# First layer's edges: ten of every 28 edge columns added by TensorE through one-hots into PSUM, eighteen by GpSimd

## The chip, the cores and the metric

The kernel runs on one core of a Trainium2 chip. A core has five engines that each run their own instruction list and meet only at semaphores: TensorE (PE in the profile, its weight loads PEld), VectorE (DVE), ScalarE (ACT), GpSimd (POOL) and SyncE (SP), which here only issues transfers. On-chip memory is SBUF with 128 partitions, and PSUM with eight banks of 512 fp32 words per partition, into which TensorE writes. The metric is the device time of one execution in microseconds; lower is better.

## The reference, cut to what matters

Four layers of a graph network over 3125 nodes, 128 features and 100000 edges, sorted by `dst`. Only the first layer's edge part is touched:

```python
# called with edge_row = src, edge_col = dst, edge_val = edge_weight
msgs = edge_val[:, None] * x[edge_col]
agg = jax.ops.segment_sum(msgs, edge_row, num_segments=N)
ul = jax.nn.relu(_lin(agg, W1w, W1b) + _lin(x, U1w, U1b))
rl = jax.nn.relu(_lin(agg, W2w, W2b) + _lin(x, U2w, U2b))
```

So each edge reads the row of its `dst` node, weighs it, and adds it to the row of its `src` node. `src` is in no order: the additions are a scatter-add of 100000 rows into 3125.

## The kernel before

The edges lie in 128 lanes (partitions) of 784 consecutive edges each. One "column" is the edge with the same number in every lane: 128 edges. A loop of 28 turns (`TURNS`) takes 28 columns (`BODY`) each. The stage is `layer0_edges`, lines 441 to 630; its node part is `layer0_nodes` from line 667, and `setup_phase` before it prepares indices, weights and zeroed tables.

In a turn the work goes in four units of seven columns (`SEVEN`). All engines' lists are written by hand, in the same order, and semaphores with counts hold them together:

- SyncE loads half-turns of node rows (`xr`), which only have a row where a node's segment starts.
- VectorE carries rows along the lane (line 565, one instruction per column, each waits for the one ahead), so that every column has its row.
- ScalarE weighs each column (line 624) into `xv`.
- Two edges of one column may have the same `src`, and one scatter must not add to one row twice. So TensorE spreads the sources over the lanes (line 599, seven 128x128 products), VectorE compares (line 570, `eq`), TensorE sums the rows of equal sources (line 608), and ScalarE copies the sums out to `rows` (line 630). With three wide and three small instructions (lines 576 to 586) VectorE marks all but the first edge of each source, which go to spare rows of the table.
- GpSimd issues one scatter-add to DRAM per column (line 533), into one of four tables in turn (`TABS`); before each it waits until the last addition to that table has landed.

All rows and products are fp32. In `layer0_nodes` the four tables are loaded, added by VectorE (lines 890 to 892), transposed by TensorE (line 757, banks 0 and 1 in turn) and multiplied by weights.

The calls that the steps of the prediction touch, besides those: line 550 starts a turn on VectorE, lines 586 and 565 end one turn's naming and begin the next turn's carry; `setup_phase` has ScalarE's copies of transposed x (line 310) and the zeroing of the tables (line 316).

Of the kernel before, what the change touches and what calls it, by code (L numbers as in the profile page):

```python
# [7 lines left out]
I32 = mybir.dt.int32  # L8
# [20 lines left out]
SEVEN = 7  # L29
TABS = 4  # L30
# [6 lines left out]
HS = D + H1  # L37
BIG = 1e30
# [53 lines left out]
def allocate(nc, ctx):  # L92
# [40 lines left out]
    m.arena = sb("arena", [P, 35040])  # L133
    m.psum = ctx.enter_context(nc.psum_tensor("psum", [P, 8, 512], F32))

    m.seg_rows = dram("seg_rows", [EP + NP, D])
# [13 lines left out]
class Arena:  # L150
# [5 lines left out]
    def __call__(self, *shape, dt=F32):  # L156
        n = 1
        for s in shape:
            n *= s
        words = n if dt != BF16 else -(-n // 2)  # L160
        ap = self.m.arena[:, self.at:self.at + words]
        self.at += words
        assert self.at <= 35040, self.at
        if dt != F32:
            ap = ap.bitcast(dt)
        if len(shape) == 2:
            ap = ap.rearrange("p (a b) -> p a b", b=shape[1])
        if len(shape) == 3:
            ap = ap.rearrange("p (a b c) -> p a b c", b=shape[1], c=shape[2])
        return ap  # L170


def setup_phase(nc, m, I):

    with phase(nc, "setup_phase") as sem:
# [24 lines left out]
        w_nat = A(SLOTS, P)  # L200

# [11 lines left out]
        scattered = sem("x_scattered")  # L213
        ps = m.psum
# [5 lines left out]
        with nc.Block() as block:  # L220

            @block.gpsimd
            def _(eng):
# [24 lines left out]
                eng.wait_ge(const, 14)  # L248
                eng.memset(neutral[:, R1 - RH:R1 + D], -BIG).then_inc(const, 1)

                eng.wait_ge(l_x, 32)
# [9 lines left out]
            def _(eng):  # L261
                eng.wait_ge(fixed, 6)
                for tile, name, s in ((dst, "dst", l_dst), (m.src[:, 0:T], "src", l_edge),
# [9 lines left out]
                eng.wait_ge(const, 15)  # L273
# [5 lines left out]
                for rows, width in ((m.rows1, R1), (m.rows2, R2), (m.rows3, D)):  # L279
                    eng.dma_start(rows[EP + 1:EP + 1 + P, :], zeros[:, 0:width]).then_inc(zeroed, 16)  # L280

            @block.scalar
            def _(eng):
# [19 lines left out]

                for g in range(WGROUPS):
# [15 lines left out]
            def _(eng):  # L320
                eng.wait_ge(const, 15)
# [16 lines left out]
                eng.matmul(ps[:, 5, 0:P], whole.broadcast_to([P, P]), m.ident[:, :], start=True, stop=True).then_inc(whole_done, 1)  # L338
                eng.wait_ge(l_w, 16 * (len(TRANSPOSED) + 2))
# [15 lines left out]
            def _(eng):  # L355
# [15 lines left out]
                eng.wait_ge(const, 15)  # L371
# [51 lines left out]
                eng.wait_ge(l_edge, 16 * 9)  # L423
                step(eng.tensor_copy(same, m.src[:, 0:T]))
                step(eng.tensor_copy(typf, typ))
                step(eng.scalar_tensor_tensor(out=m.src_rel[:, 0:T], in0=same, scalar=float(REL), in1=typf, op0=ALU.mult, op1=ALU.add))
# [6 lines left out]

S_DEG = 7
# [3 lines left out]
SMALL = len(COLUMNS) + 1 + len(ROWS) + 1 + 5 + 1  # L438


def layer0_edges(nc, m, I):


    with phase(nc, "layer0_edges") as sem:
        A = Arena(m)
        xr = [A(HALF, D) for _ in range(2)]
        xv = [A(SEVEN, D) for _ in range(2)]
        eq = [A(SEVEN, P) for _ in range(2)]
        before = A(SEVEN, P)
        rows = [A(SEVEN, D) for _ in range(4)]  # L450
        idx = [A(SEVEN, dt=I32) for _ in range(4)]
# [4 lines left out]
        rank = A(SEVEN)  # L456
        ranks = A(SEVEN)
        ps = m.psum

        def spread_bank(u):  # L460
            return ps[:, 2 * (u % 2):2 * (u % 2) + 2, :].rearrange("p a (b c) -> p (a b) c", c=P)[:, 0:SEVEN, :]

        def sum_bank(u):
            return ps[:, 4 + 2 * (u % 2):6 + 2 * (u % 2), :].rearrange("p a (b c) -> p (a b) c", c=P)[:, 0:SEVEN, :]

        first = sem("lane_first_row")
        landed = [sem(f"x_rows_landed{h}") for h in range(2)]
        carried = sem("x_carried")
# [3 lines left out]
        sources = sem("sources_spread")  # L472
        eq_made = sem("eq_made")
        ranked = sem("ranks")
# [3 lines left out]
        UN = BODY // SEVEN  # L478
        RANK = 5

        zeros = A(T * 4)
        cleared = sem("zeros_set")
        dst_cleared = sem("dst_scores_cleared")
        unit_added = sem("units_added")

        with nc.Block() as block:

            @block.sync
            def _(eng):
                def load(h, t):  # L490
                    eng.dma_start(xr[h], lanes(m.seg_rows)[:, t, :]).then_inc(landed[h], 16)

                load(0, bass.ds(0, HALF))
                with eng.Fori(0, TURNS - 1) as i:
# [4 lines left out]

                    hold(eng, carried, i * BODY + HALF + 2)  # L500
                    hold(eng, weighed, i * BODY + HALF + 1)
                    load(0, bass.ds(i * BODY + BODY, HALF))
                hold(eng, carried, (TURNS - 1) * BODY + 2)
# [10 lines left out]
            def _(eng):  # L514
# [6 lines left out]
                with eng.Fori(0, TURNS) as i:  # L521
                    for u in range(UN):
                        eng.wait_ge(kept, i * UN + u + 3)
                        eng.wait_ge(ranked, (i * UN + u + 1) * RANK + 1)
                        for k in range(SEVEN):
                            s = u * SEVEN + k
                            j = s % TABS

                            hold(eng, added[j], 16 * (i * (BODY // TABS) + s // TABS) + 16)
                            if k == TABS - 1:  # L530

                                eng.nop().then_inc(unit_added, 1)
                            eng.indirect_dma_start(out=m.tabs[j], out_offset=bass.IndirectOffsetOnAxis(ap=idx[u][:, k:k + 1], axis=0),  # L533
                                                   in_=rows[u][:, k, :], in_offset=None, compute_op=ALU.add).then_inc(added[j], 16)
                for j in range(TABS):
                    eng.wait_ge(added[j], 16 + 16 * (TURNS * BODY // TABS))

            @block.vector
            def _(eng):
                eng.memset(zeros, 0.0).then_inc(cleared, 1)  # L540
                eng.engine_nop().then_inc(unit_added, UN)
                eng.engine_nop().then_inc(carried, 1)
                eng.engine_nop().then_inc(ranked, 1)
                eng.engine_nop().then_inc(eq_made, 2)
                eng.wait_ge(first, 16)
                with eng.Fori(0, TURNS) as i:

                    eng.wait_ge(carried, i * BODY + 1)
                    hold(eng, ranked, i * UN * RANK + 1)
# [5 lines left out]
                    for u in range(UN):  # L555
                        h = u // 2
                        if u % 2 == 0:
                            eng.wait_ge(landed[h], 16 * i + 16)

                        for k in range(SEVEN):  # L560
                            s = u * SEVEN + k
# [6 lines left out]
                        eng.wait_ge(sources, i * UN + u + 1)  # L568
                        eng.wait_ge(summed, i * UN + u + 1)
                        eng.tensor_tensor(eq[u % 2], spread_bank(u), spread(srcs[:, u * SEVEN:(u + 1) * SEVEN], 2, [P, SEVEN, P]),  # L570
                                          ALU.is_equal).then_inc(eq_made, 1)
                        eng.wait_ge(eq_made, i * UN + u + 3)
                        eng.wait_ge(ranked, (i * UN + u) * RANK + 1)

                        at = (i * UN + u) * RANK
                        eng.tensor_tensor(before, eq[u % 2], spread(m.lower[:, :], 1, [P, SEVEN, P]), ALU.mult).then_inc(ranked, 1)
                        eng.wait_ge(ranked, at + 2)
                        eng.tensor_reduce(rank, before, AX.X, ALU.add).then_inc(ranked, 1)
                        eng.wait_ge(ranked, at + 3)
                        eng.tensor_scalar(ranks, rank, 1.0, None, ALU.min).then_inc(ranked, 1)  # L580
                        eng.wait_ge(ranked, at + 4)
                        eng.tensor_tensor(ranks, ranks, to_spare[:, u * SEVEN:(u + 1) * SEVEN], ALU.mult).then_inc(ranked, 1)
                        eng.wait_ge(ranked, at + 5)

                        eng.wait_ge(unit_added, i * UN + u + 2)
# [1793 lines left out]
```

## Time and profile before

| | us |
|---|---|
| median of 3 runs | 5948.16 |
| lowest, highest | 5945.37, 5962.5 |
| profiled execution, first to last instruction | 5806.3 |
| of it the first layer's scatters, first to last start | 208.5 to 1736.7 |
| GpSimd busy, whole span | 4196.4 (72%) |
| VectorE busy | 3538.7 (61%) |
| ScalarE busy | 1519.4 (26%) |
| TensorE busy | 874.9 (15%) |

The span counts from the first to the last instruction on the core; the runs' time has 142 us more around it (5948.16 less 5806.3). Shares are averages over stages with different limits. A row of the timeline view has its start, its duration, the engine, the line, the operation and its tiles; "x7" merges seven instructions, and the bracket is the idle time ahead of it with what ended it. A fp32 matmul leaves two records in this trace: line 608 runs 784 times and has 1568 records.

### The profile page before, as it was taken

What the parts mean: (1) busy time and instruction counts of PE and PEld (TensorE: products, weight loads), DVE (VectorE), ACT (ScalarE), POOL (GpSimd) and SP (SyncE); (2) the same over time, 40 slices, a digit from 0 to 9 for tenths busy, and PEclk for the clock granted to TensorE, in tenths of its full rate; (3) what the DMA queues carried; (4) which work ended last, traced back from release to release, by engine and by line L of the source; (5) the groups of instructions that cost most, each with busy time, mean ns of one, the idle gap of its engine ahead of it and who ended that gap; (6) DMA issues with size and microseconds to landing.
All of it is one profiled execution on the core that took longest, in us unless ns stands there. A gap on an engine that the chain in (4) does not pass through costs nothing. (4 is left out here: it accounts for less than half of the span.)

```text
span 5806.3 us, 42204 instructions
## 1 busy us (share of the span) xinstructions
PE 874.9 (15%) x4882; PEld 740.8 (13%) x4882; DVE 3538.7 (61%) x7890; ACT 1519.4 (26%) x4753; POOL 4196.4 (72%) x3318
## 2 busy tenths in 40 slices
PE   2433433433416000000000200000000400000002
PEld 1433333333313000000000100000000200000001
DVE  9544444444425987888887666666666644444445
ACT  0222222222213487787774200000000200000000
POOL 0688888888872777777773588888888167777775
PEclk9766656656657555555555555555555655555556
DMA  9544444444454366666665355555554223333332
GB/s 388 123 72 65 65 72 66 65 72 65 65 88 126 125 242 218 231 244 238 234 222 192 126 173 170 178 166 174 173 171 163 64 82 99 97 95 99 99 93 78
DMA packets 303234, 810.08 MB, mean 140 GB/s; under 512 B 66421, under 2 KB 203653, under 8 KB 290978
## 3 DMA queue, kind: packets, MB, share of 16 engines
q0 software_dynamic: 207216, 273.88, 23.6%
q1 hardware_dynamic: 83266, 473.91, 21.6%
q10 hardware_dynamic: 12528, 60.37, 2.6%
q14 instruction: 215, 1.76, 0.1%
q8 instruction: 9, 0.15, 0.0%
HBM read 344.94 MB, written 462.98 MB: 139 GB/s over the span
## 5 line engine op out<-in xcount | busy, mean ns | idle before, releaser
L533 POOL DMA_INDIRECT tab<-arena x784 | 1280.1, 1633 | 263.7 <-issue 181.5
L1670 POOL DMA_INDIRECT arena<-table,arena x784 | 990.3, 1263 | 238.9 <-issue 238.9
L2122 POOL DMA_INDIRECT arena<-table,arena x784 | 806.4, 1029 | 352.8 <-issue 249.5
L1093 POOL DMA_INDIRECT arena<-table,arena x588 | 717.0, 1219 | 183.8 <-issue 178.0
L1139 ACT ACTIVATE arena<-arena 128x128 f32<-128x128 f32 x1974 | 597.0, 388 | 190.1 <-DVE arena L1247 185.6
L1247 DVE SCALAR_TENSOR_TENSOR arena<-arena 128x512 f32<-128x512 f32 x728 | 545.5, 749 | 10.8
L2154 DVE SCALAR_TENSOR_TENSOR arena<-edge_w,arena 128x128 f32<-128x128 f32 x784 | 210.8, 346 | 519.4 <-DMA arena<-table,arena 519.4
L624 ACT ACTIVATE arena<-arena 128x128 f32<-128x128 f32 x784 | 241.2, 388 | 948.1 <-DVE arena L565 948.1
L586 DVE TENSOR_TENSOR arena<-arena 128x7 int32<-128x7 f32 x112 | 18.8, 168 | 690.6 <-POOLq L70 690.3
L608 PE MATMUL psum<-arena 128*128 128x128 f32 x1568 | 329.7, 392 | 726.5 <-ACT arena L624 726.1
L608 PEld LDWEIGHTS psum<-arena 128*128 128x128 f32 x1568 | 301.4, 294 | 747.4 <-ACT arena L624 746.8
L1320 PE MATMUL psum<-ident,arena 128*128 128x128 f32 x15 | 3.7, 428 | 2525.5 <-DVEq L1348 2525.5
L1741 DVE TENSOR_TENSOR arena<-arena 128x1792 f32<-128x1792 f32 x56 | 113.4, 2025 | 361.8 <-DMA arena<-table,arena 254.4
L1320 PEld LDWEIGHTS psum<-ident,arena 128*128 128x128 f32 x15 | 2.7, 214 | 2526.0 <-DVEq L1348 2525.8
L599 PE MATMUL psum<-ident,arena 128*128 128x128 f32 x1568 | 264.3, 342 | 211.6 <-DVE arena L553 211.6
L2160 DVE SCALAR_TENSOR_TENSOR arena<-arena 128x128 f32<-128x128 f32 x784 | 278.6, 355 | 27.8
L565 DVE SCALAR_TENSOR_TENSOR arena<-arena 128x128 f32<-128x128 f32 x784 | 276.5, 353 | 29.5 <-DVE arena L553 5.6
L1769 DVE SCALAR_TENSOR_TENSOR arena<-arena 128x136 f32<-128x136 f32 x784 | 276.5, 353 | 16.7 <-DVE arena L1762 15.9
L2133 ACT ACTIVATE arena<-src 128x14 int32 x56 | 12.0, 214 | 1046.6 <-DMA arena<-table,arena 1046.6
L599 PEld LDWEIGHTS psum<-ident,arena 128*128 128x128 f32 x1568 | 257.0, 257 | 219.4 <-issue 219.3
L1732 DVE SCALAR_TENSOR_TENSOR arena<-arena 128x128 f32<-128x128 f32 x784 | 271.9, 347 | 7.3 <-DMA arena<-query,lane_first 6.2
L1093 POOL DMA_INDIRECT xT<-table,arena x196 | 225.3, 1149 | 59.7 <-issue 58.8
(372 smaller groups left out, 3303.4 us busy)
## 6 DMA issues: line engine op xcount, KB each, us to landing
rows<-arena SPq DMA_DIRECT2D x56, 3808.0 KB
arena<-seg_rows SPq DMA_DIRECT2D x112, 896.0 KB, 4.5
rows<-arena SPq DMA_DIRECT2D x56, 1008.0 KB, 4.2
seg_rows<-arena ACTq DMA_DIRECT2D x28, 1792.0 KB
rows<-arena SPq DMA_DIRECT2D x56, 896.0 KB, 4.0
arena<-table,arena POOLq DMA_INDIRECT x2156
tab<-arena POOLq DMA_INDIRECT x784, 3.4
table<-arena SPq DMA_DIRECT2D x25, 264.0 KB, 2.0
```

The source lines that it names most:

```text
L533: eng.indirect_dma_start(out=m.tabs[j], out_offset=bass.IndirectOffsetOnAxis(ap=idx[u][:, k:k + 1], axis=0), in_=rows[u][:, k, :], in_offs ...
L565: eng.scalar_tensor_tensor(out=xr[h][:, j, :], in0=prev, scalar=keeps[:, s:s + 1], in1=xr[h][:, j, :], op0=ALU.mult, op1=ALU.add).then_inc ...
L599: t = eng.matmul(spread_bank(u)[:, k, :], srcs[:, s:s + 1].broadcast_to([P, P]), m.ident[:, :], start=True, stop=True)
L608: t = eng.matmul(sum_bank(v)[:, k, :], eq[v % 2][:, k, :], xv[v % 2][:, k, :], start=True, stop=True)
L1093: eng.indirect_dma_start(out=feat[k][:, j, :], out_offset=None, in_=m.table1, in_offset=bass.IndirectOffsetOnAxis(ap=idx[k][:, j:j + 1], a ...
L1139: eng.activation(apart[:, t, r * D:(r + 1) * D], feat[k][:, t, 0:D], ACT.Copy, scale=hot[k % 2][:, t, r:r + 1]).then_inc(masked, 1)
L1247: v.put(eng.scalar_tensor_tensor(out=row[:, j, 0:SUM], in0=row[:, j - 1, 0:SUM] if j else old, scalar=keeps[h][:, j:j + 1], in1=apart[:, j ...
L1670: eng.indirect_dma_start(out=kv[k][:, j, :], out_offset=None, in_=m.table2, in_offset=bass.IndirectOffsetOnAxis(ap=idx[k][:, j:j + 1], axi ...
L1732: eng.scalar_tensor_tensor(out=q[k][:, j, :], in0=q[k][:, j - 1, :] if j else q[k - 1][:, HALF - 1, :], scalar=carry_keeps[k % 2][:, j:j + ...
L1769: v.put(eng.scalar_tensor_tensor(out=row[:, j, 0:MAX], in0=row[:, j - 1, 0:MAX] if j else old, scalar=keeps[h][:, j:j + 1], in1=row[:, j, ...
L2122: eng.indirect_dma_start(out=feat[h][:, j, :], out_offset=None, in_=m.table3, in_offset=bass.IndirectOffsetOnAxis(ap=idx[h][:, j:j + 1], a ...
L2160: v.then(eng.scalar_tensor_tensor(out=rows[h][:, j, :], in0=rows[h][:, j - 1, :] if j else rows[1 - h][:, HALF - 1, :], scalar=resets[:, s ...
```

## The change

Of each turn's 28 columns, 18 go the old way and 10 a new one. A half-turn of 14 columns is cut in 3, 2, 3, 2, 3, 1: threes are "grouped", the others "placed".

- **Placed columns.** VectorE makes a one-hot of the column's sources against all node numbers, 128x3125 fp32 (`hot`, five buffers). TensorE multiplies the weighed column (stationary) with the one-hot (moving), in seven products of 512 columns at most, into PSUM banks 0 to 6, which keep their sums for the whole stage.
- **Grouped columns.** The spreading of sources is gone from TensorE: `setup_phase` transposes `src` once and stores it in DRAM (`src_lanes`), and SyncE loads a half-turn's sources spread over all partitions (`keys`). VectorE compares; TensorE multiplies with a 129th column of powers of two that says which edge is first, in one bank, and VectorE names rows with two small instructions instead of five. GpSimd scatters as before, into three tables.
- **setup_phase.** ScalarE casts `src` to fp32, TensorE transposes it, ScalarE copies it out, SyncE stores it; these stand ahead of the weights' transposes. GpSimd writes the node numbers. One table less is zeroed.
- **layer0_edges** begins with seven matmuls of zeros that clear banks 0 to 6.
- **layer0_nodes** adds three tables, and TensorE adds the transposed sum onto banks 0 to 6 with a product against the identity in place of a transpose. The gates' products take other banks, so that they wait for other readers.

```diff
+GROUP = 3
+GROUPS = 6
+PER_HALF = GROUPS // 2
+POOLED = GROUP * GROUPS
+PLACED = BODY - POOLED
+HOTS = 5
+TABS = 3
```

In `setup_phase`, on ScalarE:

```diff
+                eng.activation(srcf, m.src[:, 0:T], ACT.Copy).then_inc(srcf_made, 1)
+                eng.wait_ge(src_done, 1)
+                for k, n in enumerate((4, T // SRCB - 4)):
+                    eng.activation(turned_src[0:SRCB, 4 * k:4 * k + n, :], ps[0:SRCB, 3 + k, 0:n * P].rearrange("p (a b) -> p a b", b=P),
+                                   ACT.Copy).then_inc(src_kept, 1)
```

In `layer0_edges`, GpSimd's loop:

```diff
+                    for g in range(GROUPS):
+                        eng.wait_ge(kept, i * GROUPS + g + 2)
+                        eng.wait_ge(ranked, (i * GROUPS + g + 1) * 2 + 1)
+                        for k in range(GROUP):
+                            hold(eng, added[k], 16 * (i * GROUPS + g) + 16)
```

VectorE's loop:

```diff
+                        for s in grouped(g) + placed(g):
...
                             eng.scalar_tensor_tensor(out=xr[h][:, j, :], in0=prev, scalar=keeps[:, s:s + 1], in1=xr[h][:, j, :],
                                                      op0=ALU.mult, op1=ALU.add).then_inc(carried, 1)
...
+                        eng.tensor_tensor(eq[g % 2], keys[h][:, g % PER_HALF, :].rearrange("p (k l) -> p k l", l=P),
+                                          spread(srcs[:, at:at + GROUP], 2, [P, GROUP, P]), ALU.is_equal).then_inc(eq_made, 1)
+                        for s in placed(g):
+                            eng.wait_ge(put, i * PLACED + n + 1)
+                            eng.tensor_scalar(hot[n % HOTS], m.node_ids, srcs[:, s:s + 1], None, ALU.is_equal).then_inc(hot_made, 1)
+                            n += 1
+                        if g:
+                            name_rows(i, g - 1)
+                    name_rows(i, GROUPS - 1)
```

TensorE's clearing and its loop:

```diff
+                for c, (_, w) in enumerate(CHUNKS):
+                    eng.matmul(ps[:, c, 0:w], zeros[:, 0:P], zeros[:, 0:w], start=True, stop=False, skip_group_check=True)
...
+                        for k in range(GROUP):
+                            t = eng.matmul(sums[:, k, 0:D + 1], eq[g % 2][:, k, :], xv[g % 2][:, k, 0:D + 1], start=True, stop=True)
+                        t.then_inc(summed, 1)
+                        for s in placed(g):
+                            eng.wait_ge(hot_made, i * PLACED + n + 1)
+                            eng.wait_ge(weighed, i * BODY + s + 2)
+                            for c, (lo, w) in enumerate(REALCH):
+                                t = eng.matmul(ps[:, c, 0:w], xp[n % HOTS], hot[n % HOTS][:, lo:lo + w], start=False, stop=False,
+                                               skip_group_check=True)
+                            t.then_inc(put, 1)
```

In `layer0_nodes`, TensorE's transposing of the sum and its gates:

```diff
-                        t = eng.transpose(ps[:, k % 2, n * P:(n + 1) * P], agg[0][:, b, :], m.ident[:, :])
+                        t = eng.matmul(ps[:, k, n * P:(n + 1) * P], agg[0][:, b, :], m.ident[:, :], start=False, stop=True,
+                                       skip_group_check=True)
...
+                    if k % 2:
+                        eng.wait_ge(r_made, k)
+                    elif k:
+                        eng.wait_ge(u_made, k - 1)
                     eng.matmul(u, w("L0_gnn_U1w"), m.xT[:, at:at + n], start=True, stop=False)
+                    eng.wait_ge(agg_k, k + 1)
```

TensorE's list inside a turn, before: seven products that spread a unit's sources (L599), then seven that sum the unit ahead of it (L608). `arena` is the SBUF area that all these tiles lie in.

```order
L591 ISA
L596 ISA
L599 MATMUL psum<-ident,arena 128x128 x7
L596 REGISTER_ALU
L599 MATMUL psum<-ident,arena 128x128 x7
L603 REGISTER_ALU
L604 ISA
L608 MATMUL psum<-arena 128x128 x7
L599 MATMUL psum<-ident,arena 128x128 x7
```

TensorE's list now, from the clearing of the banks to the second group: L681 sums a group, L687 places a column.

```order
L669 MATMUL psum<-arena 128x512 x6
L669 MATMUL psum<-arena 128x128
L673 UNCONDITIONAL_BRANCH
L673 ISA
L677 ISA
L679 REGISTER_ALU
L681 MATMUL psum<-arena 128x129 x3
L684 ISA
L685 REGISTER_ALU
L687 MATMUL psum<-arena 128x512 x6
L687 MATMUL psum<-arena 128x53
```

The 28 spreading products of a turn are gone, the 28 summing ones are 18 with 129 columns, and 70 products of the placed columns have come in, two columns behind each group but the third and sixth, which have one.

VectorE's list of one unit before, from the last carried column (L565) to the next unit's first:

```order
L565 SCALAR_TENSOR_TENSOR arena<-arena 128x128
L568 REGISTER_ALU
L570 TENSOR_TENSOR arena<-psum,arena 128x896
L572 REGISTER_ALU
L576 TENSOR_TENSOR arena<-arena,lower 128x896
L577 REGISTER_ALU
L578 TENSOR_REDUCE arena<-arena 128x7
L579 REGISTER_ALU
L580 TENSOR_SCALAR arena<-arena 128x7
L581 REGISTER_ALU
L582 TENSOR_TENSOR arena<-arena 128x7
```

VectorE's list of one group now, the second, from its last carried column (L648) to the third group's first; L622 and L627 name the rows of the group ahead:

```order
L648 SCALAR_TENSOR_TENSOR arena<-arena 128x128
L652 REGISTER_ALU
L654 TENSOR_TENSOR arena<-arena 128x384
L658 REGISTER_ALU
L659 TENSOR_SCALAR arena<-arena 128x3125
L658 REGISTER_ALU
L659 TENSOR_SCALAR arena<-arena 128x3125
L622 SCALAR_TENSOR_TENSOR arena<-arena 128x3
L624 REGISTER_ALU
L627 TENSOR_TENSOR arena<-arena 128x3
L647 REGISTER_ALU
L648 SCALAR_TENSOR_TENSOR arena<-arena 128x128
```

Three instructions of 896 elements per unit have given way to one of 384 per group, and one of 3125 per placed column stands ahead of the naming of rows. At a turn's end the naming of the sixth group stands ahead of the next turn's first carried column.

## Rows read from the trace of the kernel before

**Rows 1.** The page: its head, and the granted clock in 40 slices.
```profile
span 5806.3 us, 42204 instructions
...
PEclk9766656656657555555555555555555655555556
```
**Rows 2.** All instructions of line 533: shortest, median, longest ns, first and last start.
```profile
L533 POOL DMA_INDIRECT tab<-arena x784: 1548/1558/2381, 208.5 to 1736.7; - x196
...
DMA to landing us min/median/max: 3.2/3.4/17.8
```
**Rows 3.** Groups by line, 208 to 1738 us: busy us, mean ns | idle before.
```profile
L533 POOL DMA_INDIRECT tab<-arena x784 | 1280.1, 1633 | 263.7 <-issue 181.5 <-DMA tab<-arena 55.2 <-DVE arena L586 13.9
...
L565 DVE SCALAR_TENSOR_TENSOR arena<-arena 128x128 f32<-128x128 f32 x770 | 271.6, 353 | 28.8 <-DVE arena L553 5.4
...
L576 DVE TENSOR_TENSOR arena<-arena,lower 128x896 f32<-128x896 f32 x110 | 120.3, 1093 | 11.8
```
**Rows 4.** Timeline where one turn of the edge loop gives way to the next.
```profile
1025.36 0.92 ACT L630 ACTIVATE arena<-psum 128x896 f32<-128x896 f32 x1 [8.13 <-POOLq L70]
1025.38 0.17 DVE L586 TENSOR_TENSOR arena<-arena 128x7 int32<-128x7 f32 x1 [7.31 <-POOLq L70]
...
1026.14 0.55 DVE L550 COPY arena<-keep 128x28 f32 x1 [0.60 <-DVE arena L586]
...
1027.19 2.67 DVE L565 SCALAR_TENSOR_TENSOR arena<-arena 128x128 f32<-128x128 f32 x7 [0.20 <-DVE arena L553]
```
**Rows 5.** Timeline of TensorE in other stages where products follow without idle time.
```profile
1758.77 1.92 PE L767 MATMUL psum<-xT,wt 128*128 128x512 f32 x2
1760.48 1.44 PE L768 MATMUL psum<-xT,wt 128*128 128x512 f32 x2
...
1794.80 0.38 PE L778 MATMUL psum<-arena,wt 128*128 128x128 f32 x2
1795.02 0.39 PE L780 MATMUL psum<-arena,wt 128*128 128x128 f32 x2
...
4605.37 3.60 PE L1888 MATMUL psum<-arena,wt 128*128 128x512 f32 x8
4608.80 3.60 PE L1897 MATMUL psum<-arena,wt 128*128 128x512 f32 x8
```
**Rows 6.** Stretches: length, busy us of each engine, granted clock, DMA share, GB/s.
```profile
193.72:1738.30 1544.58, 580.51 (x3136) 551.88 (x3136) 716.45 (x1540) 337.24 (x923) 1280.87 (x786) 0.64 0.48 70
...
4605.00:4633.00 28.00, 28.00 (x68) 12.45 (x67) 15.08 (x13) 11.00 (x16) 0.00 (x0) 1.00 0.00 1
```
**Rows 7.** Setup's timeline, VectorE beside GpSimd's scatters, and line 580's durations.
```profile
147.71 0.97 DVE L409 TENSOR_TENSOR keep<-arena 128x783 f32<-128x783 f32 x1
149.68 0.63 DVE L414 TENSOR_SCALAR arena<-arena 128x784 f32<-128x784 f32 x1
154.21 1.85 POOL L255 DMA_INDIRECT seg_rows<-xN,start  x1 [0.30 <-issue]
154.90 4.30 DVE L429 TENSOR_SCALAR other_rel<-arena 128x784 bf16<-128x784 f32 x4
160.14 0.97 POOL L255 DMA_INDIRECT seg_rows<-xN,start  x1 [0.30 <-issue]
...
L580 DVE TENSOR_SCALAR arena<-arena x112: 170/244/476, 201.2 to 1680.3; 128x7 f32<-128x7 f32 x112
```
**Rows 8.** The stage's two neighbours: setup's end and the node part.
```profile
tab<-arena ACTq DMA_DIRECT2D x4, 1600.0 KB, 12.4
...
164.01 0.27 ACT L310 ACTIVATE xT<-psum 128x128 f32<-128x128 f32 x1
...
189.35 2.67 DVE L540 MEMSET arena<- 128x3136 f32 x1 [29.82 <-PEq L590]
...
1771.22 0.60 PE L757 MATMUL psum<-ident,arena 128*128 128x128 f32 x4
1771.26 0.69 DVE L890 TENSOR_TENSOR arena<-arena 128x512 f32<-128x512 f32 x1 [1.47 <-DMA arena<-tab]
```

More of the change, by code:

```diff
@@ L438, with grouped, placed, through @@
 SMALL = len(COLUMNS) + 1 + len(ROWS) + 1 + 5 + 1
+def grouped(g):
+    first = (g // PER_HALF) * HALF + 5 * (g % PER_HALF)
+    return list(range(first, first + GROUP))
+def placed(g):
+    last = grouped(g)[-1]
+    return [s for s in (last + 1, last + 2) if s // HALF == last // HALF]
+def through(g):
+    return (placed(g) or grouped(g))[-1] + 1
 def layer0_edges(nc, m, I):
@@ L446, in layer0_edges @@
         xr = [A(HALF, D) for _ in range(2)]
[L447 to L451, printed above, removed]
+        xv = [A(GROUP, SLOT) for _ in range(2)]
+        xp = [A(D) for _ in range(HOTS)]
+        keys = [A(PER_HALF, GROUP * P) for _ in range(2)]
+        eq = [A(GROUP, P) for _ in range(2)]
+        rows = [A(GROUP, SLOT) for _ in range(GROUPS)]
+        idx = [A(GROUP, dt=I32) for _ in range(GROUPS)]
+        hot = [A(N) for _ in range(HOTS)]
         srcs = A(BODY)
@@ L455, in layer0_edges @@
         to_spare = A(BODY)
-        rank = A(SEVEN)
-        ranks = A(SEVEN)
+        order_floor = A(1)
+        repeat = A(GROUP)
+        zeros = A(T * 4)
+        assert A.at <= ARENA - N
         ps = m.psum
[L460 to L464, printed above, removed]
+        sums = ps[:, 7, 0:GROUP * SLOT].rearrange("p (k c) -> p k c", c=SLOT)
         first = sem("lane_first_row")
         landed = [sem(f"x_rows_landed{h}") for h in range(2)]
+        keys_in = [sem(f"keys_landed{h}") for h in range(2)]
         carried = sem("x_carried")
@@ L521, in _ @@
                 with eng.Fori(0, TURNS) as i:
[L522 to L534, printed above, removed]
+                    for g in range(GROUPS):
[3 more added lines that the diff above has]
+                            hold(eng, added[k], 16 * (i * GROUPS + g) + 16)
+                            if k == GROUP - 1:
+                                eng.nop().then_inc(group_added, 1)
+                            eng.indirect_dma_start(out=m.tabs[k], out_offset=bass.IndirectOffsetOnAxis(ap=idx[g][:, k:k + 1], axis=0),
+                                                   in_=rows[g][:, k, 0:D], in_offset=None, compute_op=ALU.add).then_inc(added[k], 16)
                 for j in range(TABS):
-                    eng.wait_ge(added[j], 16 + 16 * (TURNS * BODY // TABS))
+                    eng.wait_ge(added[j], 16 + 16 * TURNS * GROUPS)
             @block.vector
@@ L575, in _ @@
[L575 to L581, printed above, removed]
@@ new lines, in _ @@
+                    for g in range(GROUPS):
+                        eng.wait_ge(eq_made, i * GROUPS + g + 2)
+                        eng.wait_ge(weighed, i * BODY + grouped(g)[-1] + 2)
+                        eng.wait_ge(kept, i * GROUPS + g + 1)
+                        for k in range(GROUP):
[8 more added lines that the diff above has]
+                            t.then_inc(put, 1)
+                            n += 1
```

192 lines of the change are left out of this document (115 added, 77 removed).

## The prediction

> **What bounds the kernel now.** I read the page's head first, for the span that the sum is made against [rows 1]: 5806.3 us, where the median of the runs is 5948.16, so 142 us lie around it and are taken as unchanged. Then line 533, the scatter-adds of the stage that is changed [rows 2]: 784 of them between 208.5 and 1736.7 us, so (1736.7 - 208.5) / 783 = 1.952 us each, 54.65 us per turn of 28 columns. The group of that line [rows 3] shows why: 1633 ns busy and 263.7 / 784 = 0.34 us idle, most of it "issue", time in which it waited for nobody. GpSimd is the bound of this stage. TensorE is busy 580 of 1545 us there, at a granted clock of 0.64, that is between its levels of 1.2 and 2.4 GHz, and VectorE 716 us [rows 6]. At a turn's change everybody else waits for GpSimd's queue: 8.13 and 7.31 us [rows 4].
>
> So a turn gets shorter only if GpSimd's work shrinks and nothing else then needs over 54.65 us. The question is what a placed column costs TensorE.
>
> **GpSimd.** 18 scatters in place of 28: 18 x 1.952 = 35.1 us per turn. Three tables instead of four mean that a scatter waits for the one three places ahead; that one has 3 x 1.86 = 5.6 us and needs 3.4 to land [rows 2]: no cost.
>
> **TensorE, a placed column.** Six fp32 products of 512 columns and one of 53. The trace has such products back to back: eight records, that is four products, from 4605.37 to 4608.80, 0.858 us each, at granted clock 1.00, 2.4 GHz [rows 5, 6]. Six are 5.15 us. A small product is paced by its two weight loads: 0.22 us between 1794.80 and 1795.02 [rows 5]. The 53 columns alone would be 53 / 512 x 0.858 = 0.09. I take 0.22, the measured small product: **5.37 us a column**, 5.24 at least. Ten are 53.7 us (52.4 at least).
>
> **TensorE, grouped columns.** 18 products of 129 columns at 0.22 to 0.24: 4.2 us. The 28 spreading products go; they lay beside GpSimd's work and bring nothing back. TensorE's own work is 57.9 us a turn, 56.4 at least, already over 54.65.
>
> **VectorE.** Per turn 28 carried columns at 2.67 / 7 = 0.38 [rows 4], 10.7 us; six compares of 384 elements, each between the 0.38 of 128 elements and the 0.69 of 512 [rows 4, 8], about 0.55, 3.3 us; ten one-hots of 3125 elements; 12 small instructions at 0.17 and the turn's start, 4 us. The one-hot has two nearest rows of its kind, per-partition compare in SBUF: 0.17 us for 7 elements and 0.63 for 784 [rows 7], which gives 0.17 + 3118 x 0.46 / 777 = 2.0 us. If it ran at the rate of the two-input row, 0.97 for 783, it would be up to 3.9. I take 2.0, since those rows are the same operation. Sum 38 us, and 57 at the high price: beside TensorE's work either way, with five one-hot buffers, four columns ahead.
>
> **The turn's change, where VectorE is late.** TensorE's last work of a turn is sum 6 and one placed column (5.37). VectorE names group 6 only behind sum 6, and only then starts the next turn. From the end of sum 6: hop and ScalarE's copy of 387 elements, about 0.6 (0.92 for 896 [rows 4]); two small instructions 0.45; from there to the first carried column 1.64 (1025.38 + 0.17 to 1027.19 [rows 4]); five carried 1.9; compare 0.55: the compare is ready at about 5.2, TensorE wants it at 5.4. No wait. But the first one-hot follows at 7.3, and TensorE has done its three sums at 6.1: **1.3 us of waiting per turn**. The bounds: 0, if the copy and the start are quicker, to 4.2, if the one-hot costs 3.4 to 3.9 or is held up by a scatter of 1.56 us [rows 2]. Elsewhere in the turn VectorE names a group and then has 10 us of placed columns ahead of it: no wait.
>
> **The turn:** 53.7 + 4.2 + 1.3 = **59.2 us** (56.4 to 62) against 54.65.
>
> **The stage's ends.** TensorE clears seven banks first, behind the memset that ends at 192.0 [rows 8]. Cold products are 1.71 us apart [rows 5] (1760.48 - 1758.77), warm 0.86, so it takes 5.4 to 10.7 us; I take 8.6 and start the first sums at 200.6. 28 turns end TensorE at 200.6 + 28 x 59.2 = 1858.2. The last three scatters start behind the last sum, 5.37 before that: copy and naming 1.15, two scatters 3.7, so the last one starts 0.5 before TensorE ends, at 1857.7. It was 1736.7 [rows 2]: **+121 us**.
>
> **Setup.** ScalarE's cast, seven transposes and two copies stand ahead of the weights' transposes, which were long done when ScalarE wanted them: cast 0.9, seven products at half clock 3, copies 1.1, and the 20 weights' transposes that are not done ahead any more, 3: estimates from ScalarE's 0.92 for 896 elements and TensorE's 0.43 (1.71 / 4) for 128 [rows 4, 5]. That is some 8 us on ScalarE's list, whose last copy was at 164.0. Then the tables' zeroing, landed 12.4 us after issue with four [rows 8]; a quarter of the bytes less, some 4 us. Net +4 (-1 to +9). GpSimd's 3125 node numbers lie in 141 us of idle time ahead of its first scatter.
>
> **Node part.** One addition of 0.69 us less ahead of the first product. The transposes have one record each (four in 0.44 us up to the next product), products two at 0.22: +0.44 on each of six full chunks, +2.6. The gates' product waits now for ScalarE to empty the bank of the chunk ahead (by 0.27 us for 128 and 0.92 for 896 elements [rows 4, 8] about 0.6 for 512, of which 0.3 to 0.6 a chunk show): +2.7. Net **+4** (-3 to +8). It had been TensorE that set the pace there [rows 8].
>
> **Sum:** 121 + 4 + 4 = +129. 5948.16 + 129 = **6077 us**. Low: 28 x 56.4 + 200.1 = 1779.3, +43, less 4: 5987. High: 62 a turn is 1936, +199, and 17: 6164.
>
> **A rule against the row.** VectorE and GpSimd meet in setup: scatters of line 255 take 0.97 us, but 1.85 while line 429 runs [rows 7]. So long one-hots will stretch scatters. The Trainium skill, page "SBUF — State Buffer", section "Who interferes with whom", has it that a VectorE instruction in a two-port mode and a GpSimd instruction exclude each other for the whole length of the one that came first. The row agrees in direction (0.88 more beside instructions of 1.07 us). By either, ten one-hots add at most 20 us to GpSimd's 35.1: 55, still under 59.2.
>
> **Rivals.**
> 1. **Contention at the turn's change.** A one-hot waits for a scatter in flight, 1.56 us, and the next behind it too; then the stretched scatters hold the named rows back. For it: the sixth group's scatters run just when VectorE begins the turn. Against: five buffers of slack elsewhere. 62 to 64 us a turn, 6160 to 6215. Chance 0.10.
> 2. **Faster: a placed column is cheap and GpSimd or VectorE sets the turn.** It decides from a column under (54.65 - 4.2 - 1.3) / 10 = 4.9 us. If it were half of 5.37, TensorE would need 32 us, VectorE's 38 with its waits, or GpSimd's 35.1 with stretched scatters, would set some 40 to 53 a turn: 5540 to 5900. For it: nothing in the trace; all rows of 512 fp32 columns have 0.858. The Trainium skill, page "TensorE: Matmul & The Clock Gate", section "Back-to-back issue gap", gives some 216 ns between products of 512 columns at the full clock; by it a column would be 1.5 us and the change much faster. The trace does not agree for fp32: two records and 0.858. Chance 0.05.
> 3. **The clock stays low.** With products 1.71 us apart a turn is 10 x 10.7 + 18 x 0.46 = 115 us and the time 7650. For it: 0.64 in this stage now. Against: TensorE idles over half of it now, and the dense 28 us at 4605 have 1.00 [rows 6]; it will be dense throughout. Chance 0.03.
> 4. **Within 0.3%** (about what a measurement of this kernel can tell from no change): the low price of everything and a gain in the node part. Chance 0.02.
>
> **Chances and range.** The forecast, TensorE at full clock sets the turn at 56.4 to 62 us, has 0.80. The range is its bounds, 5987 to 6164, taken as 5985 to 6165, and leaves out some 2 in 10 (rivals 2, 3, 4 and most of 1). Faster 0.05, same 0.02, slower 0.93.
>
> **What would show it.** TensorE busy nearly without a gap from 200 to 1860 us at clock 1.0, products of 512 columns 0.858 apart; GpSimd's idle time, once "issue", now behind VectorE's naming or ScalarE's copy; one-hots near 2.0 us; one gap of 1 to 2 us a turn on TensorE, ended by VectorE's first one-hot. Wrong would be: a column under 4.9 us, a clock well under 1, one-hots near 3.9, or TensorE's gaps at other groups.

## The result and the profile after

| | before | after |
|---|---|---|
| median of 4 runs each, us | 5951.8 | 6073.1 |
| lowest to highest | 5945.37 to 5962.5 | 6060.67 to 6075.35 |
| span of the profiled execution | 5806.3 | 6059.0 |

The ratio is 1.0203, with an interval of 1.0186 to 1.0221: the change makes the kernel 2.0% slower, by 121 us. 6077 was forecast. The page of the kernel after, against [rows 1]: its head, TensorE's row of the 40 slices and the granted clock in tenths.

```profile
span 6059.0 us, 47682 instructions
PE 1932.9 (32%) x6720; PEld 1009.4 (17%) x6720; DVE 3736.6 (62%) x7999; ACT 1578.7 (26%) x4812; POOL 3935.9 (65%) x3040
PE   2799999999997000000001100000000500000002
PEclk9999999999998555555555555555555755555556
```

TensorE is full for ten slices, 151 us each, and 70% busy in the one on either side, at a clock near 1. Next GpSimd's scatter-adds (now line 598, in [rows 2, 3] line 533), then VectorE's one-hots (line 659): the views of one line, with minimum, median and maximum in ns, first and last start, and what ended the idle time ahead of them.

```profile
L598 POOL DMA_INDIRECT tab<-arena x504: 1547/1568/3170, 210.2 to 1845.6; - x168
  DVE arena L627: 501.4, 136
  issue: 115.3, 356
  DMA tab<-arena: 7.6, 12
L659 DVE TENSOR_SCALAR arena<-arena x280: 1826/1842/1937, 199.6 to 1820.2; 128x3125 f32<-128x3125 f32 x140
  PE psum L687: 17.9, 28
```

504 scatters take (1845.6 - 210.2) / 503 = 3.251 us each, 58.5 us for the 18 of a turn, where 28 took 54.65. These scatters come in bunches with waits between, so this is a little short: from one turn's wait of TensorE to the next (1024.17 to 1082.91, below) it is 58.74 us. GpSimd has 624 us of idle time, 501 of them until VectorE's naming (line 627): it is no longer the bound. TensorE, whose products with the one-hots are line 687, is. The view of stretches (length, busy time and count of PE, PEld, DVE, ACT and POOL, clock, DMA) of the stage's middle:

```profile
1000.00:1300.00 300.00, 296.77 (x901) 148.42 (x901) 162.83 (x295) 70.47 (x176) 188.44 (x93) 1.00 0.38 72
```

The timeline at a turn's change, where the prediction set its one gap. Sums of a group are line 681 (six records are three products), ScalarE's copy 703, naming 622 and 627, the turn's start 633 to 636, the carry 648, the compare 654, the one-hots 659, spread keys and weight loads left out.

```profile
1016.57 0.90 PE L681 MATMUL psum<-arena 128*128 128x129 f32 x6
1017.30 5.48 PE L687 MATMUL psum<-arena 128*128 128x512 f32 x14
1017.50 0.50 ACT L703 ACTIVATE arena<-psum 128x387 f32<-128x387 f32 x1 [10.93 <-PE psum L681]
1018.13 0.23 DVE L622 SCALAR_TENSOR_TENSOR arena<-arena 128x3 f32<-128x3 f32 x1 [11.01 <-ACT arena L703]
1018.39 0.16 DVE L627 TENSOR_TENSOR arena<-arena 128x3 int32<-128x3 f32 x1
1019.14 0.18 DVE L633 COPY arena<-keep 128x28 f32 x1 [0.59 <-DVE arena L627]
1019.37 1.55 POOL L598 DMA_INDIRECT tab<-arena  x1 [6.15 <-DVE arena L627]
1019.91 1.90 DVE L648 SCALAR_TENSOR_TENSOR arena<-arena 128x128 f32<-128x128 f32 x5 [0.20 <-DVE arena L636]
1021.23 2.89 POOL L598 DMA_INDIRECT tab<-arena  x1 [0.30 <-issue]
1021.72 0.55 DVE L654 TENSOR_TENSOR arena<-arena 128x384 f32<-128x384 f32 x1
1022.19 3.60 DVE L659 TENSOR_SCALAR arena<-arena 128x3125 f32<-128x3125 f32 x2
1022.62 0.90 PE L681 MATMUL psum<-arena 128*128 128x129 f32 x6
1024.17 1.12 PE L687 MATMUL psum<-arena 128*128 128x512 f32 x2 [0.65 <-DVE arena L659]
1024.42 2.80 POOL L598 DMA_INDIRECT tab<-arena  x1 [0.30 <-issue]
```

The same place one turn later, in a view of TensorE alone:

```profile
1082.91 10.97 PE L687 MATMUL psum<-arena 128*128 128x512 f32 x28 [0.65 <-DVE arena L659]
```

TensorE stops once in a turn, for 0.65 us, until the first one-hot (28 such waits, 17.9 us in all). The column from 1017.30 to 1022.62 took 5.32 us. Two scatters that meet the one-hots from 1022.19 on last 2.89 and 2.80 us in place of 1.55.

At the stage's head the clearing (line 669) takes 8.49 us, and the first sums follow at 200.34, as worked out (8.6 and 200.6):

```profile
192.01 8.49 PE L669 MATMUL psum<-arena 128*128 128x512 f32 x14 [23.70 <-DVE arena L605]
200.34 0.83 PE L681 MATMUL psum<-arena 128*128 128x129 f32 x6
```

### The profile page after: what moved, and what is told of

The parts are those of the page before. It is cut to its first block and busy times, and to the rows that moved or that the text cites. A ratio compares the mean times of both kernels' runs of the same rounds, so it can differ in the third digit from the quotient of the medians.

```text
span 6059.0 us, 47682 instructions
## 1 busy us (share of the span) xinstructions
PE 1932.9 (32%) x6720; PEld 1009.4 (17%) x6720; DVE 3736.6 (62%) x7999; ACT 1578.7 (26%) x4812; POOL 3935.9 (65%) x3040
## 3 DMA queue, kind: packets, MB, share of 16 engines
q10 hardware_dynamic: 12384, 58.74, 2.4%
## 5 line engine op out<-in xcount | busy, mean ns | idle before, releaser
L687 PE MATMUL psum<-arena 128*128 128x512 f32 (+1 forms) x3920 | 1526.6, 544 | 17.9 <-DVE arena L659 17.9
L598 POOL DMA_INDIRECT tab<-arena x504 | 1028.9, 2041 | 624.3 <-DVE arena L627 501.4
L687 PEld LDWEIGHTS psum<-arena 128*128 128x128 f32 x3920 | 712.0, 190 | 831.4 <-issue 831.4
L1420 PE MATMUL psum<-ident,arena 128*128 128x128 f32 x15 | 3.7, 428 | 2531.9 <-DVEq L1448 2531.9
L1239 ACT ACTIVATE arena<-arena 128x128 f32<-128x128 f32 x1974 | 597.5, 388 | 174.7 <-DVE arena L1347 124.9
L659 DVE TENSOR_SCALAR arena<-arena 128x3125 f32<-128x3125 f32 x280 | 506.8, 1843 | 0.0
L622 DVE SCALAR_TENSOR_TENSOR arena<-arena 128x3 f32<-128x3 f32 x168 | 36.8, 219 | 682.2 <-ACT arena L703 682.2
L1420 PEld LDWEIGHTS psum<-ident,arena 128*128 128x128 f32 x15 | 2.7, 214 | 2532.5 <-DVEq L1448 2532.3
L703 ACT ACTIVATE arena<-psum 128x387 f32<-128x387 f32 x168 | 83.0, 494 | 894.9 <-PE psum L681 894.9
L648 DVE SCALAR_TENSOR_TENSOR arena<-arena 128x128 f32<-128x128 f32 x784 | 275.7, 352 | 27.5 <-DVE arena L636 5.6
L715 ACT ACTIVATE arena<-arena 128x128 f32<-128x128 f32 x504 | 197.7, 402 | 348.5 <-DVE arena L648 347.6
```

The source lines that it names most:

```text
L598: eng.indirect_dma_start(out=m.tabs[k], out_offset=bass.IndirectOffsetOnAxis(ap=idx[g][:, k:k + 1], axis=0), in_=rows[g][:, k, 0:D], in_of ...
L648: eng.scalar_tensor_tensor(out=xr[h][:, j, :], in0=prev, scalar=keeps[:, s:s + 1], in1=xr[h][:, j, :], op0=ALU.mult, op1=ALU.add).then_inc ...
L659: eng.tensor_scalar(hot[n % HOTS], m.node_ids, srcs[:, s:s + 1], None, ALU.is_equal).then_inc(hot_made, 1)
L687: t = eng.matmul(ps[:, c, 0:w], xp[n % HOTS], hot[n % HOTS][:, lo:lo + w], start=False, stop=False, skip_group_check=True)
L1239: eng.activation(apart[:, t, r * D:(r + 1) * D], feat[k][:, t, 0:D], ACT.Copy, scale=hot[k % 2][:, t, r:r + 1]).then_inc(masked, 1)
```

## The experiments

Each ratio is against the kernel before, timed beside the run. A turn's length is worked out from first and last scatter as above, unless another way is named.

### Both kernels once more, with traces

The spans differ by 253 us and the times by 121. Theory A: the profiled execution of before was itself shorter, in a part that the change doesn't touch. Theory B: 142 us do lie around the span of before, as the prediction took it, so that another trace of it has 5806 us again. No edit.

> The kernel before, unchanged. Theory A: the profiled execution shown of before (5806.3 us) was 142 us quicker than the runs, and nothing to speak of lies around a span (the changed kernel's span is 6059.0 and its time 6060.67). Then this span is within a few us of its own time, near 5950, and the difference sits in one stage; by the changed kernel's trace that is the last layer's edge loop, whose 784 gathers took 1055 us in the trace of before and 1171 in that of after: here near 1170. Rival B: 142 us do lie around the span: the span is near 5806 and the last layer's gathers take near 1055. The first layer's scatters take 1528 us from first to last start by both.

> The changed kernel, unchanged, for its spread and for the last layer's loop. The prediction's steps expect 1.02 times before, the last scatter of the first layer near 1845 us, TensorE's turn 58.4 us. Theory A (the last layer's loop has a quick and a slow form, whatever the kernel): its 784 gathers take either near 1055 or near 1170 us. Rival: the change itself slows that loop, and it takes 1170 here and 1055 with the kernel before.

Measured: before 5938.55 us (ratio 0.9999, 0.9989 to 1.0009) with a span of 5929.1; after 6068.59 (1.0207, 1.0186 to 1.0228) with 6068.0. The same line in the last layer, the gathers of its edge loop, in the shown trace of before, in the new one, and in the one of after:

```profile
L2122 POOL DMA_INDIRECT arena<-table,arena x784: 940/945/2065, 4672.2 to 5727.2; - x196
```
```profile
L2122 POOL DMA_INDIRECT arena<-table,arena x784: 940/945/2587, 4685.5 to 5843.7; - x196
  DVEq L2163: 117.9, 14
```
```profile
L2222 POOL DMA_INDIRECT arena<-table,arena x784: 942/947/2811, 4803.2 to 5974.5; - x196
  DVEq L2263: 129.7, 14
```

The loop lasts 1055.0 us in the shown trace of before, 1158.2 in the new one, 1171.3 in after, and 1153 to 1169 in all seven other traces of this study, whatever the kernel. Theory A holds: nothing of any size lies around a span (6060.67 was the time of the execution with the span of 6059.0), and the shown execution was an uncommonly quick one: 5806.3 us lies 105 below the fastest timed run of this kernel on record (5911.01). What is missing in it is a wait of GpSimd for VectorE's queue, 14 times. VectorE's carry chain (line 2160) in the new trace and in the shown one:

```profile
4955.84 0.40 DVE L2160 SCALAR_TENSOR_TENSOR arena<-arena 128x128 f32<-128x128 f32 x1 [0.36 <-DVE arena L2160]
4956.55 1.13 DVE L2160 SCALAR_TENSOR_TENSOR arena<-arena 128x128 f32<-128x128 f32 x3 [0.31 <-DVE arena L2160]
4958.67 0.35 DVE L2160 SCALAR_TENSOR_TENSOR arena<-arena 128x128 f32<-128x128 f32 x1 [1.00 <-DVE arena L2160]
```
```profile
4940.20 5.45 DVE L2160 SCALAR_TENSOR_TENSOR arena<-arena 128x128 f32<-128x128 f32 x14
```

The same 14 dependent instructions run back to back in 5.45 us there, and with gaps of 0.31 to 1.05 us here, in some chains only: the one of the new trace that starts at 4934.83 takes 5.45 us as well. Why the gaps come is open. Against the new trace of before, after is 121 us longer up to the last start of the second layer's gathers (line 1193 against 1093: 3166.3 for 3045.4) and 130 us longer in all. The medians of these two runs differ by 130 us as well.

### One product in place of seven

Does the number of TensorE's products set the turn? Six of the seven products of a placed column are left out, so that the sums of most nodes lack their placed edges.

```diff
-                            for c, (lo, w) in enumerate(REALCH):
+                            for c, (lo, w) in enumerate(REALCH[:1]):
```

> Of the seven products of a placed column only the first is left, so six sevenths of the placed sums are missing from the result. Theory of the prediction: TensorE's products set the turn, so the turn falls from 58.4 us to what the next engine needs: TensorE itself would need 10 x 0.86 + 4.2 = 13 us; VectorE 38 us, GpSimd 18 scatters with those stretched by one-hots, 18 x 2.38 = 43. So 38 to 46 us a turn, 340 to 570 us less than the changed kernel. Rival: VectorE's one-hots and their contention with GpSimd hold the turn above 54 us: then it falls by less than 120 us.

Measured: 5668.01 us, 0.9539 (0.9523 to 0.9555). The scatters of this kernel, by their durations and by their busy and idle time:

```profile
L598 POOL DMA_INDIRECT tab<-arena x504: 1552/2157/3532, 210.5 to 1449.0; - x168
L598 POOL DMA_INDIRECT tab<-arena x504 | 1075.9, 2135 | 180.5 <-issue 125.6 <-DVE arena L627 28.0 <-DMA tab<-arena 16.4
```

A turn is 44.3 us, 14.2 less, and 28 x 14.2 = 398 of the 401 us of difference to after. TensorE was the bound. What takes over is GpSimd, with next to no idle time, but its scatters are longer: 2.135 us in the mean.

### Short one-hots as well

Are the scatters long because of the one-hots? The same, with one-hots of 512 node numbers in place of 3125 (the same products are left out, and the rest of each one-hot).

```diff
-                            eng.tensor_scalar(hot[n % HOTS], m.node_ids, srcs[:, s:s + 1], None, ALU.is_equal).then_inc(hot_made, 1)
+                            eng.tensor_scalar(hot[n % HOTS][:, 0:512], m.node_ids[:, 0:512], srcs[:, s:s + 1], None, ALU.is_equal).then_inc(hot_made, 1)
```

> As the run with one product of seven, and the one-hot has only the 512 columns that this product reads; the same part of the sums is missing. Theory: in that run GpSimd sets the turn of 44.3 us, because scatters beside a one-hot of 1.84 us are stretched from 1.56 to up to 3.2 us; one-hots of about 0.5 us stretch them by at most 0.5, so the turn falls to 36 to 39 us, near 18 x 1.95 = 35.1, and the time by another 150 to 230 us. Rival: the stretched scatters were filling time that GpSimd would wait anyway, for names and copies that come late; then GpSimd's idle time grows and the turn stays above 42 us.

```profile
L598 POOL DMA_INDIRECT tab<-arena x504: 1547/1558/1949, 205.3 to 1267.6; - x168
L598 POOL DMA_INDIRECT tab<-arena x504 | 800.4, 1588 | 274.1 <-issue 123.4 <-DMA tab<-arena 82.2 <-ACT arena L703 54.8
```

Measured: 5475.76 us, 0.9262 (0.9233 to 0.9291), a turn of 38.0. Not one scatter is above 1.95 us now. So ten one-hots of 1.84 us stretch 18 scatters by 18 x (2.135 - 1.588) = 9.8 us a turn, of which 6.3 show, since some idle time appears in its place (82 us until a table's last addition has landed). 18.4 us of one-hots a turn give 9.8 us of stretch. The Trainium skill, page "SBUF — State Buffer", section "Who interferes with whom", has it that of a VectorE instruction in a two-port mode and a GpSimd instruction the one that issued first blocks the other fully. The direction agrees, but not the order: the one-hots themselves stay near 1.84 to 1.89 us, and in the kernel after the scatter that began at 1021.23, ahead of the one-hot at 1022.19, is the one that is stretched. That it is this port that the scatters wait for is not shown; shown is that they are stretched beside long one-hots and not beside short ones.

### One-hots made by the two-input instruction

The same values by an instruction with two tensor operands, which takes 3.4 us in place of 1.84: does the turn grow by just the delay of its first one-hot?

```diff
-                            eng.tensor_scalar(hot[n % HOTS], m.node_ids, srcs[:, s:s + 1], None, ALU.is_equal).then_inc(hot_made, 1)
+                            eng.tensor_tensor(hot[n % HOTS], m.node_ids, srcs[:, s:s + 1].broadcast_to([P, N]), ALU.is_equal).then_inc(hot_made, 1)
```

> The one-hots are made by an instruction with two tensor inputs in place of the per-partition compare. Theory: it takes 3.3 to 3.4 us in place of 1.84 (0.97 for 783 elements), and all of it but the first of a turn is hidden: the turn grows by the 1.5 us by which the first one-hot is later, 42 us in all (0.7%). Rival: VectorE becomes the bound through waits, and the turn grows by over 4 us, 110 us in all.

```profile
L659 DVE TENSOR_TENSOR arena<-arena x280: 3403/3406/3410, 199.6 to 1900.2; 128x3125 f32<-128x3125 f32 x140
  PE psum L687: 61.9, 28
1002.25 12.66 PE L687 MATMUL psum<-arena 128*128 128x512 f32 x28 [2.21 <-DVE arena L659]
1064.25 10.97 PE L687 MATMUL psum<-arena 128*128 128x512 f32 x28 [2.21 <-DVE arena L659]
1000.00:1300.00 300.00, 288.96 (x857) 143.57 (x857) 235.62 (x284) 66.84 (x168) 205.66 (x88) 0.98 0.37 68
1003.00:1004.00 1.00, 1.00 (x2) 0.34 (x1) 1.00 (x1) 0.00 (x0) 0.54 (x1) 0.50 0.00 0
```

Measured: 6140.64 us, 1.0341 (1.0324 to 1.0358), 72 above after, where 42 were expected. The one-hot is 3.406 us, 1.56 longer, and the 28 waits grow by 44.0 us in all, 1.57 each: the mechanism is right. The size was missed because a turn grew by more: from the first of these waits to the last (203.15 to 1861.79) it takes 61.43 us on average, in the kernel after 58.75 in the same way, 2.68 less, and only 1.57 of it is the wait. The rest lies behind the wait. In 19 of the 28 turns the two columns that follow it take 12.5 to 12.7 us, and in the other nine, every third turn, 10.97 as in after: 19 x 1.67 / 28 = 1.1 us a turn. In a slow turn the granted clock is 0.50 from 1003 to 1005 us, its lower level, and 1.00 again from 1006 on; in the quick one that follows it is 1.00 from 1062 to 1070. So a pause of 2.2 us is followed by products at the lower clock in two turns of three, and one of 0.65 us never is. What sets the third turn apart is open.

### The weighed column in two bf16 parts

The forecast's turning point was a column under 4.9 us. Here the one-hot is bf16 (0 and 1 are exact), and the weighed column is cut into a bf16 part and the bf16 rest, so that each of the seven products is made twice, with some 16 of 24 bits kept. ScalarE makes the upper part, VectorE the rest (0.34 us a column).

```diff
+                            eng.scalar_tensor_tensor(out=xq[n % HOTS], in0=xr[h][:, s % HALF, :], scalar=vals[:, s:s + 1], in1=xp[n % HOTS],
+                                                     op0=ALU.mult, op1=ALU.subtract).then_inc(hot_made, 1)
...
+                            for c, (lo, w) in enumerate(REALCH):
+                                t = eng.matmul(ps[:, c, 0:w], xq[n % HOTS], hot[n % HOTS][:, lo:lo + w], start=False, stop=False,
+                                               skip_group_check=True)
```

> A placed column at half the price, nothing left out: the one-hot is bf16, and the weighed column is split into two bf16 parts (ScalarE makes the upper, VectorE the rest with one more instruction of 0.38 us a column), each multiplied with the one-hot. Theory: a product of 512 columns in bf16 needs a quarter of the fp32 one's 0.858 us, so a column costs 2.7 to 2.9 in place of 5.37, TensorE 33 us a turn, VectorE 42, and GpSimd with its stretched scatters sets the turn at 44 to 46 us as in the run with one product: 5660 to 5720 us, 0.953 to 0.963 times before. Rival: the split's waits between ScalarE, VectorE and TensorE make a chain that holds the turn above 50 us: over 5820.

```profile
L602 POOL DMA_INDIRECT tab<-arena x504: 1555/2737/3649, 212.2 to 1510.6; - x168
L602 POOL DMA_INDIRECT tab<-arena x504 | 1140.3, 2262 | 177.2 <-issue 132.9 <-DVE arena L632 20.0 <-DMA tab<-arena 15.9
999.82 1.50 PE L695 MATMUL psum<-arena 128*128 128x512 bf16 x7
1001.15 1.50 PE L698 MATMUL psum<-arena 128*128 128x512 bf16 x7
```

Measured: 5713.81 us, 0.9613 (0.9588 to 0.9638): 3.9% faster than before, the quickest kernel of the study that leaves nothing out. Seven bf16 products start 1.33 us after the seven ahead of them, so a column costs 2.7 us in place of 5.35, and the turn is 46.5 us. Here bf16 products have the 0.2 us apiece that the Trainium skill's page "TensorE: Matmul & The Clock Gate", section "Back-to-back issue gap", gives for a single product of 512 columns at the full clock; they do not reach the 0.131 us that it gives for a sustained stream, and fp32 ones, at 0.858, neither. The bound is GpSimd again, with scatters of 2.262 us in the mean: 18 x 2.262 + 18 x 0.35 of idle time = 47.0 us.

### Four placed columns in place of ten

In fp32, TensorE has 4 x 5.35 us a turn and 24 grouped columns; the cut is 3, 3+1, 3, 3+1 for each half-turn (eight groups a turn, four one-hot buffers). Then the same in bf16 parts: if GpSimd is the bound, it changes nothing.

```diff
-GROUPS = 6
+GROUPS = 8
...
-    first = (g // PER_HALF) * HALF + 5 * (g % PER_HALF)
+    first = (g // PER_HALF) * HALF + (0, 3, 7, 10)[g % PER_HALF]
...
-    return [s for s in (last + 1, last + 2) if s // HALF == last // HALF]
+    return [last + 1] if g % 2 else []
```

> Only 4 of 28 columns are placed, 24 are grouped in eight groups, all fp32. Theory: TensorE needs 4 x 5.37 + 24 x 0.23 = 27 us, and GpSimd sets the turn: 24 scatters at 1.95 and four one-hots that stretch one scatter each by up to 1.3, 47 to 52 us, against 54.65 before: 75 to 215 us under before, 5730 to 5870 us. Rival: grouped columns cost somewhere what placed ones save (naming, the single PSUM bank of sums), and the turn is not under 54 us: 5930 or more.

> Both: 4 placed columns with the bf16 split. Theory: TensorE bounds neither, so halving its work on placed columns changes nothing: within 0.4% of the run with 4 placed fp32 columns. Rival: TensorE's sums, late behind placed columns, hold back GpSimd there too: then it is over 1% quicker than that run.

The scatters of the first:

```profile
L598 POOL DMA_INDIRECT tab<-arena x672: 1552/1558/3090, 203.9 to 1633.8; - x168
L598 POOL DMA_INDIRECT tab<-arena x672 | 1176.5, 1751 | 264.3 <-issue 158.5 <-ACT arena L703 50.4 <-DMA tab<-arena 26.7
```

Measured: 5825.85 us, 0.9806 (0.978 to 0.9833), a turn of 51.1; with bf16 parts 5837.33, 0.983 (0.9809 to 0.9851), its scatters from 204.2 to 1634.6, a turn of 51.2, within the 0.4% that was expected. Half the work on TensorE brings nothing where TensorE isn't the bound. So the change's own idea, in fp32, pays with four placed columns, 1.9%, and costs 2.0% with ten.

## Why the prediction was right, point by point

- **TensorE becomes the bound, at full clock.** Right: 296.77 us busy of 300 at clock 1.00, and the turn falls by 14.2 us when products are left out.
- **A placed column, 5.37 us.** Two columns went from 1005.87 to 1016.57, 5.35 each. 0.858 us a product, read off eight records 2700 us later in another kind of work, carried the whole forecast: ten columns are 53.5 of the 58.7 us. Less six products of 0.858, a column leaves 0.20 us for the small product of 53 columns, which had been put at 0.22.
- **The sums, 4.2 us a turn.** Five groups take 0.73 us up to the product behind them, the one ahead of the wait 0.90: 4.55, or 10 us more in the whole stage.
- **The wait at the turn's change, 1.3 us.** The place, the releaser and the count (28) are right, the size is 0.64. The step that was mis-sized is the chain of VectorE there: the turn's start took 1.36 us (1018.39 + 0.16 to 1019.91) and not 1.64, the carried columns and the compare 2.28 (1019.91 to 1022.19) and not 2.45, and the prediction's own terms add up to 7.14 where it has 7.3. The one-hot is no part of it: it took 1.84 for 2.0, but the product behind it starts 1.98 after it (1022.19 to 1024.17). The wait is 18 us of the whole.
- **The stage's end, +121.** The last scatter starts at 1845.6 for 1857.7, 109 behind the shown trace of before and 114 behind the new one (1731.6).
- **Setup, +4 (-1 to +9).** The stage's first load is issued at 188.55 us, against 188.62 and 187.62 in the two traces of before: 0 to +1. ScalarE's last copy does end 4.4 us later (168.6 for 164.3), but GpSimd's own scatters of setup last until 184.1 (182.7 before), and the stage starts only behind both. This term was put on the path without a look at what ends last there.
- **Node part, +4 (-3 to +8).** From the stage's first issue to the first gather of the second layer it is 143.6 us, against 135.8 in the shown trace of before and 139.2 in the new one (1738.54 to 1877.7): +7.8 or +4.4. The chunks of the new kernel are 4.48 us apart, from the rows below (1879.78 - 1875.30), where they had been 3.87, from [rows 8] and the row of before below (1771.22 - 1767.35); the prediction had +0.44 and some +0.45 a chunk, and +0.6 is there. The first chunk is 7.16 us long, 1.6 more than before, and was not looked at: its eight products took 2.08 us, where later eight take 1.05. Six chunks give 1.6 + 5 x 0.6 = 4.6, which is the whole of +4.4; the other 3.4 are the difference between two executions of one kernel. From the last scatter's start to the node stage's first issue it is 1.8 us longer too (8.75 for 6.94).

```profile
1868.14 2.08 PE L854 MATMUL psum<-ident,arena 128*128 128x128 f32 x8 [22.86 <-DVE arena L992]
1875.30 1.05 PE L854 MATMUL psum<-ident,arena 128*128 128x128 f32 x8
1879.78 1.05 PE L854 MATMUL psum<-ident,arena 128*128 128x128 f32 x8
```
```profile
1767.35 0.60 PE L757 MATMUL psum<-ident,arena 128*128 128x128 f32 x4
```

- **The sum.** +129 forecast, +121 in the first medians, +130 in those of the repeats and between the like pair of traces. That it comes so near is in part luck, since terms erred both ways. Against the new trace of before: the wait -18, the sums +10, the columns -4, setup -3 and the node part with its start +2; then +5, since the last scatter of before starts 5 us earlier there than in the shown trace, and some +10 in later layers that the change doesn't touch.
- **"142 us lie around the span and are taken as unchanged": wrong.** Nothing lies around it; the shown execution was 103 us quicker in the last layer's loop, and the rest lies spread. It did no harm, since differences within the first layer were added to the median of the runs. A forecast of the span itself, 5806.3 + 129, would have missed by 124 us.
- **Rival 1, contention at the turn's change.** Half of it is there: scatters are stretched to 3.17 us. But it is GpSimd that waits and not the one-hots (1.826 to 1.937 us), and GpSimd has 501 us of waiting for names to take it from. With TensorE relieved the same contention does lengthen the turn, by 6.3 us.
- **Rival 2, a cheap column.** Not so in fp32. Its consequence was tried with bf16: below the turning point the turn is 46.5 us, in the 40 to 53 that the rival named, and for its reason, stretched scatters.
- **Rival 3, a low clock.** Fell: 1.00. The low clock behind a pause (above) was seen only behind a longer pause than this kernel has.

## What to carry to other kernels

Before moving work to an engine that idles 85% of the span, price one piece at the rate that a dense stretch of the same data type shows, and compare the sum with the turn: ten columns of 5.37 us don't fit into 54.65 us beside the sums and cost 2%, while four gained 1.9% and ten in bf16 parts 3.9%. The engine that was relieved does not fall by its removed share either: what the new work does on a third engine (here VectorE's long one-hots beside GpSimd's scatters) comes back as 9.8 us a turn, on top of the 35 that 18 scatters had been priced at. And compare a profiled span with the runs' times before a difference between them is called overhead; a second trace shows which part of it differs.

## What the runs showed of the hardware

- A scatter of 1.56 us lasts up to 3.2 us beside fp32 one-hots of 1.84 us (3.5 in the kernel with one product), and up to 4.1 beside two-input ones of 3.4 us (below, one scatter and the one-hots around it in the kernel with those); with one-hots of 0.53 us none is above 1.95. The one-hots are not slowed. The scatter below lies wholly beside one-hots and still comes to its end, so it is slowed there and not shut out. The Trainium skill, page "SBUF — State Buffer", section "Who interferes with whom", has two-input instructions of VectorE contend with what GpSimd reads from SBUF, and infers that they leave the writing of descriptors alone. These scatters were stretched; which of their accesses waited, no run here shows.

```profile
998.71 6.73 DVE L659 TENSOR_TENSOR arena<-arena 128x3125 f32<-128x3125 f32 x2
999.67 3.87 POOL L598 DMA_INDIRECT tab<-arena  x1 [0.31 <-issue]
```

- TensorE's granted clock stayed at 1.00 with one pause of 0.65 us in each turn of 58.7 us. With one of 2.2 us in 61.4 it fell to 0.50 for some 3 us behind 19 of 28 pauses, each time at a cost of 1.5 to 1.7 us, and did not fall behind the other nine.
- The last layer's edge loop, in the same code, took 1055 us in one execution and 1153 to 1171 in nine others, with gaps of 0.3 to 1.05 us between dependent VectorE instructions. Its cause is open.
